# Products that nobody reads, put into TensorE's order before two of its waits

### What does this kernel compute?

```python
xn = _ln(x, ln1_w, ln1_b)
sx = _token_shift(xn, state[:, i1])
xxx = jnp.tanh((xn + sx * maa_x) @ maa_w1).reshape(b, l, 5, 1, EXTRA_MAA)
xxx = jnp.matmul(xxx, maa_w2).reshape(b, l, 5, E)
x5 = xn[:, :, None] + sx[:, :, None] * (maa_stack + xxx)
w = jnp.exp(-jnp.exp(time_decay + jnp.tanh(x5[:, :, 1] @ decay_w1) @ decay_w2))
r, k, v = ...            # x5[3] @ Wr.T, x5[0] @ Wk.T, x5[2] @ Wv.T, by heads
g = jax.nn.silu(x5[:, :, 4] @ Wg.T)
def step(s, rkvw):
    a = k_t[:, :, :, None] * v_t[:, :, None, :]
    out = jnp.einsum('bhk,bhkd->bhd', r_t, u * a + s)
    return (a + w_t[:, :, :, None] * s, out)
att = ...                # scan of step over time, then the group norm over each head
x = x + att * g @ Wo.T
xn2 = _ln(x, ln2_w, ln2_b); sx2 = _token_shift(xn2, state[:, i0])
rr = jax.nn.sigmoid((xn2 + sx2 * ffn_maa_r) @ ffn_Wr.T)
kk = jnp.square(jax.nn.relu((xn2 + sx2 * ffn_maa_k) @ ffn_Wk.T))
x = x + rr * (kk @ ffn_Wv.T)
```

### What does the change do?

Two steps are added to TensorE's lists. f_fill writes seven products of the identity with the head mask to bank FB just before f_m21 in the list "main" (five executions); b_fill writes eight to bank BB just before b_gn0 in "second", "main" and "end" (seven executions). Each waits first for a semaphore after which its bank is free. Nobody reads what they write, and the next product written there starts anew.

```diff
--- before.py
+++ after.py
@@ -55,17 +55,17 @@
         second="""
             b_g0 f_norm b_score0 b_g1 b_g2 b_g3 b_score1 b_score2 b_score3 b_score4 b_vtok b_ktok f_lora0
             f_lora1 b_kv0 f_m20 b_kv1 f_dec1 f_m21 b_acc f_m22 f_dec2 f_m23 b_apply0 b_apply1 f_k0 b_apply2
-            b_apply3 f_k1 f_k2 f_v0 f_v1 b_gn0 b_gn1 f_k3 b_wo0 b_wo1 f_m24 f_v2 f_v3 f_r0 b_norm20 b_norm21
+            b_apply3 f_k1 f_k2 f_v0 f_v1 b_fill b_gn0 b_gn1 f_k3 b_wo0 b_wo1 f_m24 f_v2 f_v3 f_r0 b_norm20 b_norm21
             f_r1 f_r2 f_r3""".split(),
         main="""
             c_fk b_score0 c_fr0 b_score1 c_fv0 b_g0 b_score2 f_norm c_fr1 b_score3 b_g1 b_g2 b_score4 b_g3 c_fv1
-            b_ktok b_vtok f_lora0 f_lora1 f_m20 f_m21 b_kv0 b_kv1 f_dec1 f_dec2 f_m22 b_acc f_k0 f_k1 f_k2
-            b_apply0 f_k3 b_apply1 b_apply2 b_apply3 f_v0 f_m23 f_v1 f_m24 b_gn0 b_gn1 f_v2 b_wo0 b_wo1 f_r0
+            b_ktok b_vtok f_lora0 f_lora1 f_m20 f_fill f_m21 b_kv0 b_kv1 f_dec1 f_dec2 f_m22 b_acc f_k0 f_k1 f_k2
+            b_apply0 f_k3 b_apply1 b_apply2 b_apply3 f_v0 f_m23 f_v1 f_m24 b_fill b_gn0 b_gn1 f_v2 b_wo0 b_wo1 f_r0
             f_v3 b_norm20 b_norm21 f_r1 f_r2 f_r3""".split(),
         end="""
             c_fk b_score0 c_fr0 f_norm b_g0 b_score1 b_g1 c_fr1 b_score2 c_fv0 b_g2 b_score3 b_g3 c_fv1 b_score4
             f_lora0 f_lora1 f_m20 b_vtok f_dec1 f_m21 b_ktok f_m22 b_kv0 f_dec2 b_kv1 b_acc f_k0 f_k1 f_m23 f_k2
-            f_k3 b_apply0 b_apply1 b_apply2 b_apply3 f_v0 f_v1 f_v2 f_r0 b_gn0 b_gn1 f_m24 b_wo0 b_wo1 f_r1 f_v3
+            f_k3 b_apply0 b_apply1 b_apply2 b_apply3 f_v0 f_v1 f_v2 f_r0 b_fill b_gn0 b_gn1 f_m24 b_wo0 b_wo1 f_r1 f_v3
             b_norm20 b_norm21 f_r2 f_r3""".split(),
         last="""
             c_fk b_score0 c_fr0 b_score1 c_fr1 b_g0 b_score2 b_g1 b_g2 b_score3 b_g3 b_score4 b_vtok b_ktok
@@ -884,6 +884,18 @@
                     ins.then_inc(s_["fv_ready"], 1)
                 return run
 
+            def b_fill(b, par, n):
+
+                pe.wait_ge(s_["kvhalf_ready"], T * b + T)
+                for _ in range(8):
+                    nc.tensor.matmul(BB[:, 0:P], ident_s[:], hm_s[:], start=True, stop=True)
+
+            def f_fill(b, par, n):
+
+                pe.wait_ge(s_["th_ready"], 2 * b + 2)
+                for _ in range(7):
+                    nc.tensor.matmul(FB[:, 0:P], ident_s[:], hm_s[:], start=True, stop=True)
+
             def warm(n):
 
 
@@ -903,6 +915,7 @@
                 steps.update({f"b_kv{t}": b_kv(t), f"b_gn{t}": b_gn(t), f"b_wo{t}": b_wo(t),
                               f"b_norm2{t}": b_norm2(t), f"c_fv{t}": c_fv(t),
                               f"c_fr{t}": c_fr(t)})
+            steps.update(b_fill=b_fill, f_fill=f_fill)
             steps.update(f_m20=f_m20, f_pair1=f_pair(1), f_pair3=f_pair(3))
             steps.update({f"f_m2{j}": f_m2(j) for j in range(1, NMIX)})
             steps.update({f"b_apply{i}": b_apply(i) for i in range(C)})
```

### Where does the old version spend its time?

How to read it: one execution, slowest core, us unless ns; L and a number is a source line. 1 busy time by engine, 2 the same in 40 slices (tenths; PEclk the granted TensorE clock), 3 DMA queues, 4 the chain that set the end, 5 groups by cost and what they waited for, 6 DMA issues and landing times.

```text
span 792.3 us, 17248 instructions
## 1 busy us (share of the span) xinstructions
PE 708.4 (89%) x7260; PEld 489.7 (62%) x7260; DVE 505.9 (64%) x771; ACT 326.3 (41%) x639; POOL 385.0 (49%) x223
## 2 busy tenths in 40 slices
PE   5994889998899899998899988998999989997677
PEld 3781677666574675656666666756767467664343
DVE  2868855585557765685665855577655847669641
ACT  2150754239422472417532394325634067415411
POOL 1057345665447455464455655475455645373010
PEclk9896889998999999999999999999999979998989
DMA  6900000001000200002000010002000020000000
GB/s 205 379 1 27 9 2 0 2 28 62 2 1 1 88 3 1 2 1 88 2 1 1 23 65 2 0 2 88 2 1 1 1 61 2 26 1 2 3 26 26
DMA packets 13131, 24.57 MB, mean 31 GB/s; under 512 B 3841, under 2 KB 5633, under 8 KB 12033
## 3 DMA queue, kind: packets, MB, share of 16 engines
q1 hardware_dynamic: 13056, 23.47, 8.6%
HBM read 18.35 MB, written 4.19 MB: 28 GB/s over the span
## 4 chain that ended last, share of the span: by engine, by line
PE 77%; DVE 10%; ACT 7%; issue 4%; DMA 1%; POOL 1%; POOLq 0%; ACTq 0%; SPq 0%; DVEq 0%
PE FB L578 27%; PE FA L859 7%; PE BAB L841 7%; PE FB L586 7%; PE FA L882 6%; PE BAB L754 4%; PE BAB L784 3%; PE BAB L818 3%; PE BAB L569 2%; PE FA L659 2%; ACT wide L1020 2%; DVE grs L1428 2%; PE FB L697 1%; ACT wT L967 1%; PE BAB L561 1%
## 5 line engine op out<-in xcount | busy, mean ns | idle before, releaser
L455 POOL TENSOR_TENSOR mixes<-mixes 128x1024 f32<-128x1024 f32 x30 | 77.6, 2585 | 164.8 <-ACT mixes L994 164.8
L493 POOL TENSOR_TENSOR pp<-rT,kT 128x2048 f32<-128x2048 f32 (+1 forms) x32 | 109.0, 3416 | 59.3 <-DVE rT L1259 59.3
L457 POOL TENSOR_TENSOR mixes<-mixes,xnT 128x1024 f32<-128x1024 f32 x30 | 75.7, 2524 | 2.4
L578 PE MATMUL FB<-mixes,wk_s 128*128 128x256 f32 x256 | 63.7, 405 | 3.6 <-ACT wT L967 3.6
L578 PE MATMUL FB<-mixes,wv_s 128*128 128x256 f32 x256 | 65.2, 405 | 0.0
L1353 DVE TENSOR_REDUCE half<-half 128x256 f32<-128x2048 f32 (+2 forms) x32 | 64.5, 2016 | 0.5
L1337 DVE TENSOR_TENSOR half<-BAB,vp 128x2048 f32<-128x2048 f32 x24 | 55.0, 2292 | 14.6 <-PE BAB L754 14.0
L859 PE MATMUL FA<-wide,fk_s 128*128 128x256 f32 x256 | 59.4, 392 | 1.9 <-DVE wide L1517 1.8
L578 PE MATMUL FB<-mixes,wg_s 128*128 128x256 f32 x256 | 60.8, 385 | 0.0
L578 PEld LDWEIGHTS FB<-mixes,wg_s 128*128 128x128 f32 x256 | 47.3, 190 | 20.8 <-issue 15.3
L578 PEld LDWEIGHTS FB<-mixes,wk_s 128*128 128x128 f32 x256 | 50.3, 202 | 13.0 <-issue 5.5
(11 more groups left out here) (159 smaller groups left out, 1322.2 us busy)
## 6 DMA issues: line engine op xcount, KB each, us to landing
pp<-x SPq DMA_DIRECT2D x8, 512.0 KB, 4.3
xt<-x SPq DMA_DIRECT2D x8, 512.0 KB, 3.8
out<-wide SPq DMA_DIRECT2D x7, 512.0 KB, 2.8
half<-wv SPq DMA_DIRECT2D x1, 1024.0 KB, 5.1
wk_s<-wk SPq DMA_DIRECT2D x1, 1024.0 KB, 7.8
wr_s<-wr SPq DMA_DIRECT2D x1, 1024.0 KB, 9.0
wg_s<-wg SPq DMA_DIRECT2D x1, 1024.0 KB, 11.0
wo_s<-wo SPq DMA_DIRECT2D x1, 1024.0 KB, 14.0
```

What stands on the lines that cost most here:

```text
L455: nc.gpsimd.tensor_tensor(slot, slot, sx, ALU.mult).then_inc(s_["mixm_ready"], 1)
L457: nc.gpsimd.tensor_tensor(slot, slot, xnT[:, :, 1:L + 1], ALU.add).then_inc(s_["mix_ready"], 1)
L493: ins = nc.gpsimd.tensor_tensor(pp[:, i % 2, 0:size].rearrange("p (n i j) -> p n i j", i=m, j=m), spread(r.unsqueeze(3), 3, m), spread(k.u ...
L578: ins = nc.tensor.matmul(dst[:, c * L:(c + 1) * L], weight[:, q, c * P:(c + 1) * P], src[:, q, :], start=(q == 0), stop=(q == C - 1))
```

### How long did it take before?

| | before |
|---|---|
| median of three runs (lowest to highest) | 791.6 us (788.88 to 797.34) |
| the profiled execution, its span | 794.18 us, 792.3 us |
| mean granted TensorE clock | 0.937 |
| TensorE products, busy | 708.4 us (89%), 7260 instructions |
| TensorE weight loads, busy | 489.7 us (62%) |
| VectorE, ScalarE, GpSimd, busy | 505.9, 326.3, 385.0 us |
| chain that ended last, by engine | PE 77%, DVE 10%, ACT 7%, issue 4% |

### Did it help?

Change in run time: -0.9%.

| | before | after |
|---|---|---|
| median | 791.9 us (786.5 to 797.6, 20 runs) | 785.1 us (780.3 to 793.6, 20 runs) |
| ratio to before, 95% interval | | 0.991 (0.988 to 0.994) |
| profiled execution, its span | 794.18 us, 792.3 us | 782.51 us, 780.7 us |
| mean granted TensorE clock of the span | 0.937 | 0.969 |
| TensorE products busy, idle rest of the span | 708.4 us, 83.9 us | 708.0 us, 72.7 us |

The kernel became 0.9% faster. The profiled pair lies 11.6 us apart, more than the medians, since the profiled execution of before is one of its longer ones and that of after one of its shorter ones; sums from the two traces are taken against 11.6, not against 6.8.

A forecast was written before the change was run, and what follows sets the result against it. TensorE was taken to bound the kernel, busy 89% of the span with 77% of the chain of waits. About 11 us from avoided falls, less 3 to 4 us of paid fills, gave net about 7 us: 784.5 us, range 776 to 794.

The forecast's parts named there:

- both directions: Whole kernel: net about 7 us faster, 784.5 us, against the strongest way to the other side, about 798 us.
- The mechanism: At TensorE's two waits of about 2.1 us: the stop drops the clock to 0.50; products put there halve the standstill.
- a fall of the clock costs 1.7 us on TensorE's own chain: Behind each long stop, slow transposes and products cost about 0.93 + 0.79 = 1.7 us.
- the forecast's two parts: Behind the 1.98 us stop: eight transposes 1.97 against 1.04 us (0.93), eight products 2.68 against 1.89 (0.79).
- About 6.5 falls avoided, 11 us: At both waits: three in five falls of the first kind, three or four of the second; ten at most, 17 us.
- A product was taken as about 0.13 us: In both fills: by the transposes, seven products take 0.9 us and eight 1.04, leaving about 1.1 us of standstill.
- 3 to 4 us of the fills are paid: Second fill: two of seven executions find no wait, 1.04 us each; perhaps another one or two where the third stop intervenes.
- the forecast's own sum: Whole kernel: about 11 us from falls avoided against 3 to 4 us paid, net about 7 us: 784.5 us.
- the strongest contrary case: At both waits: the 1.1 us left still drops the clock, fills paid five to seven times: about 798 us; no separate chance.

### Why was the prediction right in its time and wrong in two of its terms?

The forecast was 784.5 us with both directions argued; measured were 785.1 us. The mechanism is the one it gave, and it is the main cause of the outcome: TensorE's standstills of about 2 us pulled its granted clock from 1.00 to 0.50, and the products put into them keep it up. The mean granted clock of the profiled span rose from 0.937 to 0.969, which is (1 - 0.937) x 792.3 - (1 - 0.969) x 780.7 = 25.7 us of full-clock work at most, and the trace finds 23.7 us less of TensorE's other busy time. The rest is the bill: 23.3 us of products against 11.2 us less idle time, so 12.1 us paid. The profiled pair overstates what is typical: by the medians of the runs' clocks, 0.943 before and 0.964 after, the same sum gives about 17 us.

- That a fall of the clock costs 1.7 us on TensorE's own chain is borne out. Behind the fourth wait at f_m21 the products of b_kv took 3.56 us before and 2.03 after; all of them together 22.1 and 14.7 us. Summed over half-microsecond stretches (busy time times what the clock lacks of 1.00), seven of the eight falls at the two waits in the main iterations cost 1.6 to 1.7 us and one 3.1. (Of the forecast's two parts the first, 0.93 us, was too large: it took 1.04 us for the eight transposes at full clock, and at this place they take 1.32, so 0.65; the work behind makes up the rest.)
- About 6.5 falls avoided, 11 us, was too small. By the same sum TensorE lost 21.7 us from 170 to 660 us before and nothing after. Of these, 14.9 lie behind waits that now have a fill: all five at f_m21, where three had been counted, and three at b_gn0. The other 6.8 us lie behind stops at which no fill stands and which the forecast had not counted: 1.7 behind one stop in the apply step, and 5.1 behind the 1.56 us wait in f_dec1, which after is as long and was not followed by a fall. That these also went is not shown to be the work of the fills.
- A product was taken as about 0.13 us, so a fill as 0.9 or 1.04 us, half the wait: this step failed. The size was read from transposes, which leave one record each; an ordinary product in float32 leaves two, and the fills took 1.83 and 2.05 us. The Trainium skill, page "FP8 and Floating Point Precision", section "TensorE Precision Notes", counts four passes of the array for true float32, which at 2.4 GHz and 128 columns would be an estimated 0.21 us; the trace has 1.83 / 7 = 0.26, and that decides.
- That 3 to 4 us of the fills are paid failed with it: 12.1 us in the profiled pair. Three of the seven executions of the second fill stand where before had no wait, about as many as had been allowed for, but each costs 2.05 us: 14.2 us of products took up 7.9 us of waiting. (The fifth wait at b_gn0, 2.2 us, is in the list "last", which has no fill.) The first fill put 9.1 us into 7.8. A further 4.5 us came as idle time at other stops, 2.1 of them in the apply step, which grew from 8.6 to 10.7 us.
- That the time came out right is in good part luck: the two wrong sizes have opposite signs and nearly cancel. With three and four products in place of seven and eight, which makes the fills about as long as was assumed (0.94 and 1.16 us by the trace), the kernel took 787.6 us, 0.5% faster where the forecast's own sum has 0.9%: at f_m21 the 1.24 to 1.31 us that were left still let the clock fall to 0.50 in four of five executions, as the strongest contrary case had feared, while at b_gn0 0.89 us did not.
- The contrary case as a whole, falls in spite of the fills and about 798 us, did not come: the fills as built leave 1.00 us at most at f_m21, and nothing at b_gn0 where a fill stands.

That the place matters and not the products: the same products put where TensorE has work took 816.4 us against 791.0, which is all of their 23.3 us and two more, with both waits at 2 us again and the clock at 0.941. That each fill removes the falls at its own wait and not those at the other's: with the fill at f_m21 alone b_kv ran at full clock and other stops still pulled the clock down, with the one at b_gn0 alone b_kv still took 3.54 us behind a wait of 2.10.

What stays open: the fills are worth more together than apart. Alone, the one at f_m21 gained 0.5% and the one at b_gn0 lost 0.3%, both together gained 0.9 to 1.0%, measured twice. The surplus is not in the clock: what each fill alone gave (0.956 and 0.957 from 0.943) would add up to 0.970, more than the 0.964 of both. It is in TensorE's idle time, which fell by 3.4 and by 4.0 us with one fill (profiles against that of before) and by 11.2 with both. Part of it is stops without a releaser, whose place and length differ from kernel to kernel (0.4 us before f_dec1 in the kernel before, 3.1 us with the fill at f_m21 alone, 0 with both); what decides that was not tried. Nor is it known why one stop of about 2 us sends the clock down and another of the same length does not.

The Trainium skill, page "TensorE: Matmul & The Clock Gate", section "HAM oscillation — how this bites in real kernels", describes this loss for a kernel that waits for its operands: every wait sends the clock down, and half of the throttled time is lost. The trace agrees with the half: by the mean clocks TensorE spent some 51 us less at 0.50, and its other busy time fell by 23.7 us. With "every" it agrees at f_m21, five of five, but not at b_gn0, where one wait of 1.98 us in four was followed by full clock.

### What carries over to other kernels?

Look at the granted clock behind each recurring wait of TensorE: where work behind it runs at half pace, the wait costs more than its length, and products that nobody reads pay for themselves only if they stand in the standstill itself and fill most of it (here no fall came at f_m21 with 1.20 us or less left, nor at b_gn0 with 0.90). Measure the cost of such a product from an ordinary product of the same type, not from a transpose, and count the executions that find no wait. Try each fill alone and both together: here one alone was worth nothing or less, and the pair still gained more than the other alone, by a margin at the edge of the noise (0.9 to 1.0% against 0.5%).

### What did the runs show of the hardware that had not been expected?

- Short standstills are enough to bring the clock down. At f_m21, where products on 32 rows and another short wait follow, waits of 2.10 to 2.17 us did it in all fifteen executions of the three kernels without a fill there, waits of 1.24 to 1.31 us in four of five, waits of 1.20 us or less in none. At b_gn0 1.98 us did it in three of four before, 0.89 us in none.
- The kind of stop does not decide: a wait for a DMA (2.17 us), for VectorE (1.98 us) and a stop with no releaser (2.16 and 2.38 us) were each followed by a stretch of work at half pace. Nor does the length alone: 1.98 us before, 2.07 us after and 2.25 us with the products moved away were each followed by full clock, and a wait of 1.56 us in f_dec1 was followed by slow work before and not after.
- An ordinary 128x128 product in float32 took 0.26 us at full clock (seven in 1.83), a transpose of the same tile 0.13 us (eight in 1.04).
